# A feed-forward stage on one Trainium2 core: norms applied two steps later, a broadcast normalisation, and a second product that comes out features by nodes and is turned back

## The chip, the core and the metric

The kernel runs on one core of a Trainium2 chip: TensorE (PE) multiplies matrices and transposes, VectorE (DVE), ScalarE (ACT) and GpSimd (POOL) work on tiles, SyncE (SP) issues DMAs. The metric is the device time of one launch in microseconds, lower is better.

## The reference

Two graph layers over 100000 nodes of 128 features, each followed by a residual and a layer norm. The change lies in the last part of the second layer, which per node is

```python
h = _ln(conv + x, g1, b1)                       # conv + x: skipped + agg below
ffn = gelu(h @ Wf1 + bf1) @ Wf2 + bf2           # 128 -> 512 -> 128
out = _layernorm(x + _ln(ffn + h, g2, b2))
```

All values are float32. `_ln` subtracts the mean over the 128 features, multiplies by the inverse root of the variance, then scales by `g` and adds `b`.

## The kernel before

The kernel is a list of stages: a gather and segment sum for the first layer, its dense part, edge attention for the second layer, a join, and `nodes1`, the feed-forward stage. `nodes1` goes over 196 groups of 512 nodes (`NG`; the last group has 160). A tile of a group is 128 partitions by `T` = 4 rows of 128 features.

Each engine runs its own list, written by hand as `body(j, u)` for step n = 8j + u. `walk` unrolls the first 16 steps, loops over the middle, 8 steps a turn, and unrolls the rest. `back(j, u, lag)` names the group n - lag on which an operation works in step n, so a lag says how many steps late it comes. Semaphores carry the dependences, and the order within an engine is the order in the code.

The way of group g through the stage, with its lag: SyncE loads `xs`, `skips`, `ags` (lag 0). VectorE adds `y = skips + ags`, takes its statistics (0) and normalises it into `z` (1). TensorE turns `z` into `zT_p` (2). ScalarE makes `hT = g1 * zT + b1` (2). TensorE multiplies by `Wf1` into `lin1_p`, four banks (2); ScalarE applies gelu into `act_T` (2). TensorE multiplies by `Wf2` into `lin2_p`, nodes by features, on top of a bias product (4). GpSimd makes `zg = z * g1` (1) and VectorE adds `w = lin2_p + zg` and its statistics (5). ScalarE normalises `w` into `wn` (6), GpSimd scales it to `wg` (6), VectorE adds `res = wg + xb` and its statistics (7), where `xb = xs + b2n` is GpSimd's (0). ScalarE normalises `res` into `o` (8), and SyncE stores it (9).

The three norms share one set of small operations a step (`Norms`): VectorE's `norms_spread` (`gap`, `both`, `gap`, `spread`) makes the variances of `y`, `w` and `res` out of the statistics of this step, and GpSimd's `norms_root` makes `root`, `mean`, `rstd`, `shift`, 12 columns each. ScalarE's `norms_apply_act` uses the numbers of the step before, and so does VectorE for `z`:

```python
jb, ub, k = back(j, u, 1)
act.wait_ge(n.ready, k + 1)
...
for c in range(ta):
    last = dve.tensor_scalar(z[0:pa, s, c, :], y[0:pa, ua % 2, c, :],
                             norms.rstd[0:pa, ua, 0, c:c + 1],
                             norms.shift[0:pa, ua, 0, c:c + 1], ALU.mult, ALU.add)
```

In the profile, names are written without digits: `n_lin_p` is both `lin1_p` (written by L1619) and `lin2_p` (L1608, and L1029 for its bias), `Wf_s` both weights. A float32 matmul appears as two instructions.

Of the kernel before, what the change touches and what calls it, by code (L numbers as in the profile page):

```python
# [34 lines left out]
P = 128  # L35
# [11 lines left out]
AHEAD = 2  # L47
LN_EPS = 1e-5
# [49 lines left out]
def build(nc, x, src, dst, edge_attr, W1, gamma, beta, W2, b2, eps, Wq, bq, Wk, bk, Wv, bv, We, Wskip, bskip,  # L98
# [37 lines left out]
    with ExitStack() as ctx:  # L136
# [45 lines left out]
        bf2_3 = keep("bf2_3", [3, T, D], BF16)  # L182
# [3 lines left out]
        g1_row = keep("g1_row", [P, T, D])  # L186
# [12 lines left out]
        with ExitStack() as part:  # L199
# [42 lines left out]
            with nc.Block() as block:  # L242
                @block.sync
                def _(sp):
# [32 lines left out]
                def _(act):  # L277
# [3 lines left out]
                    def row(v):  # L281
# [7 lines left out]
                             (bias[:, 3, :], row(bf2)), (bias[:, 4, :], row(b1)),  # L289
                             (g1_col[:], col(g1)), (b1_col[:], col(b1)), (gamma_col[:], col(gamma)),  # L290
                             (beta_col[:], col(beta)), (eps1[:], row(eps).to_broadcast([P, 1]))]
                    for t in range(T):
                        loads.append((bf1_col[:, t:t + 1], col(bf1[t * D:(t + 1) * D])))
                        loads.append((g1_row[:, t, :], row(g1).to_broadcast([P, D])))
# [10 lines left out]
                    act.wait_ge(s_w, 16 * 38)  # L305
# [18 lines left out]
                def _(dve):  # L324
# [89 lines left out]
                def _(pe):  # L414
# [8 lines left out]
                    pe.wait_ge(s_w, 16 * 38)  # L423
# [14 lines left out]
        nodes1(nc, sem, NG, group, geometry, x1, skipped, agg, out, half, root_d, ident, Wf1_s, Wf2_s, onesB, bf2_3,  # L438
               g1_col, b1_col, bf1_col, g1_row, g2_row, b2n_row)
# [1089 lines left out]
def nodes1(nc, sem, NG, group, geometry, x1, skipped, agg, out, half, root_d, ident, Wf1_s, Wf2_s, onesB,  # L1529
           bf2_3, g1_col, b1_col, bf1_col, g1_row, g2_row, b2n_row):  # L1530
    F = FF // D
    with ExitStack() as part:
# [31 lines left out]
        with nc.Block() as block:  # L1564
            @block.sync
            def _(sp):
                def body(j, u):
# [9 lines left out]
                    jb, ub, gb = back(j, u, 9)  # L1577
# [5 lines left out]
                walk(sp, NG, 9, body)  # L1583
# [4 lines left out]
            def _(pe):  # L1588
                def body(j, u):
                    jb, ub, gb = back(j, u, 2)  # L1590
# [8 lines left out]
                    jb, ub, gb = back(j, u, 4)  # L1599
# [122 lines left out]
            def _(pool):  # L1722
                def body(j, u):
                    g = j * U + u
                    if works(g, NG):
                        p, t = geometry(g)
                        if late(j):
                            pool.wait_ge(r_ready, g - U + 1)
# [51 lines left out]
```

## Time and profile before

| | us |
|---|---|
| median of 3 runs | 5112.65 (5108.89 to 5113.44) |
| profiled execution, its own time | 5113.25 |
| its span, first to last instruction | 5111.5 |
| busy: TensorE, VectorE, ScalarE, GpSimd | 4034.4, 2839.0, 2247.7, 3905.9 |

`nodes1` starts at 3429 us and ends with the span. The busy table is an average over all stages, so it is read there by stretches: within that stage every row of the timeline recurs with each step, a little over 8 us apart.

### The profile page before, as it was taken

To read this page: it belongs to the slowest core of one execution; us is meant where nothing else is said; L and a number is where in the kernel's file an instruction comes from. 1 tells how busy PE (TensorE), PEld (TensorE's weight loads), DVE (VectorE), ACT (ScalarE), POOL (GpSimd) and SP (SyncE) were. 2 spreads that over 40 slices of the span, in tenths; PEclk is the share of its full clock that TensorE was granted. 3 is DMA by queue.
4 is the path that set the end of the run, shared out by engine and by line. 5 is a ranking of instruction groups with operands and counts; after the bars stand their busy time and mean duration, and the time that the engine had idled before them with its cause. 6 is when DMAs were issued, how large, how long until landed. Compare 5 with 4: busy or idle time off the path is not lost. (4 is left out here: it accounts for less than half of the span.)

```text
span 5111.5 us, 87563 instructions
## 1 busy us (share of the span) xinstructions
PE 4034.4 (79%) x24439; PEld 3123.3 (61%) x24439; DVE 2839.0 (56%) x8159; ACT 2247.7 (44%) x4505; POOL 3905.9 (76%) x4561
## 2 busy tenths in 40 slices
PE   1432222666999979888898898949999999999998
PEld 1432221555666668778787788836666666666665
DVE  2110000344999933333333333339999999999997
ACT  0100000000888833222222222217777777777777
POOL 2777777760999977777777777748888888888887
PEclk9665555898999989999989989969999999999999
DMA  7611111898888844443444434422333333333332
GB/s 257 247 49 45 45 45 57 295 327 270 279 286 287 287 130 132 125 122 121 121 121 122 121 121 124 125 90 87 127 127 124 123 123 123 126 128 123 123 123 89
DMA packets 453518, 753.75 MB, mean 147 GB/s; under 512 B 127146, under 2 KB 140552, under 8 KB 453420
## 3 DMA queue, kind: packets, MB, share of 16 engines
q1 hardware_dynamic: 355902, 571.88, 33.7%
q0 software_dynamic: 63168, 117.46, 8.1%
q10 hardware_dynamic: 34350, 63.23, 3.3%
q8 instruction: 46, 0.75, 0.1%
q14 instruction: 52, 0.43, 0.0%
HBM read 504.72 MB, written 259.46 MB: 150 GB/s over the span
## 5 line engine op out<-in xcount | busy, mean ns | idle before, releaser
L1619 PE MATMUL n_lin_p<-n_hT,Wf_s 128*128 128x512 f32 x1568 | 723.8, 605 | 41.4 <-ACT n_hT L1639 40.4
L1608 PE MATMUL n_lin_p<-Wf_s,n_act_T 128*128 128x128 f32 x6256 | 750.5, 279 | 0.0
L1608 PEld LDWEIGHTS n_lin_p<-Wf_s,n_act_T 128*128 128x128 f32 x6256 | 713.1, 192 | 44.3 <-issue 44.2
L821 POOL TENSOR_TENSOR n_norms_root<-n_norms_spread,half 128x12 f32<-128x12 f32 x203 | 532.7, 2624 | 102.3 <-DVE n_norms_spread L811 102.3
L665 PE MATMUL l_total<-l_rows,l_same 128*128 128x128 f32 x784 | 185.4, 412 | 515.1 <-issue 500.6
L1706 DVE TENSOR_SCALAR n_z<-n_y,n_norms_rstd,n_norms_shift 128x128 f32<-128x128 f32 (+1 forms) x782 | 554.0, 767 | 50.3 <-POOL n_norms_shift L827 50.1
L1653 ACT ACTIVATE n_act_T<-n_lin_p,bf_col 128x512 f32<-128x512 f32 (+1 forms) x784 | 533.6, 682 | 88.7 <-PE n_lin_p L1619 82.0
L449 POOL DMA_INDIRECT l_rows<-in_x,idx_cols x392 | 399.7, 1020 | 200.4 <-issue 200.4
L449 POOL DMA_INDIRECT e_xs<-x,e_idx x392 | 403.1, 1028 | 125.2 <-issue 117.3
L1619 PEld LDWEIGHTS n_lin_p<-n_hT,Wf_s 128*128 128x128 f32 x1568 | 283.1, 191 | 352.8 <-issue 303.2
L665 PEld LDWEIGHTS l_total<-l_rows,l_same 128*128 128x128 f32 x784 | 161.0, 305 | 549.7 <-issue 547.9
L444 POOL DMA_INDIRECT agg<-l_sums,idx_cols x392 | 401.8, 1025 | 119.5 <-issue 116.7
L1405 POOL DMA_INDIRECT e_xd<-x,e_idx x392 | 393.4, 1004 | 119.6 <-issue 119.6
L444 POOL DMA_INDIRECT agg<-e_att,e_idx x392 | 389.7, 994 | 124.2 <-issue 119.1
L835 ACT ACTIVATE n_wn<-n_w,n_norms_shift,n_norms_rstd 128x128 f32<-128x128 f32 (+1 forms) x782 | 322.2, 482 | 302.7 <-POOL n_norms_shift L827 302.7
L602 DVE TENSOR_TENSOR l_same<-l_spread,dst_cols 128x512 f32<-128x512 f32 x98 | 67.7, 691 | 691.6 <-PE l_spread L655 681.2
L592 ACT ACTIVATE l_sums<-l_total 128x512 f32<-128x512 f32 x98 | 58.5, 597 | 722.5 <-DMA agg<-l_sums,idx_cols 494.9
L1269 DVE TENSOR_TENSOR e_same<-e_wide,e_dst_f 128x512 f32<-128x512 f32 x98 | 67.8, 691 | 540.4 <-PE e_wide L1353 534.8
L685 PE MATMUL l_G<-l_h 128*128 128x129 f32 x1564 | 238.5, 302 | 138.8 <-DVE l_h L624 137.8
L1738 POOL TENSOR_TENSOR n_wg<-n_wn,g_row 128x512 f32<-128x512 f32 x196 | 248.8, 1269 | 106.0 <-ACT n_wn L835 106.0
L835 ACT ACTIVATE n_o<-n_res,n_norms_shift,n_norms_rstd 128x128 f32<-128x128 f32 (+1 forms) x782 | 319.8, 482 | 3.4 <-POOL n_norms_shift L827 3.4
L685 PEld LDWEIGHTS l_G<-l_h 128*128 128x128 f32 x1564 | 205.7, 207 | 171.9 <-DVE l_h L624 171.8
(234 smaller groups left out, 9812.0 us busy)
## 6 DMA issues: line engine op xcount, KB each, us to landing
n_agg<-agg SPq DMA_DIRECT2D x390, 256.0 KB, 3.5
l_x<-in_x SPq DMA_DIRECT2D x195, 256.0 KB, 4.1
l_agg<-agg SPq DMA_DIRECT2D x195, 256.0 KB, 4.0
n_x<-in_x SPq DMA_DIRECT2D x195, 256.0 KB
x<-n_o ACTq DMA_DIRECT2D x195, 256.0 KB
e_x_rows<-x SPq DMA_DIRECT2D x195, 256.0 KB
skipped<-e_skip SPq DMA_DIRECT2D x195, 256.0 KB, 3.4
n_x<-x SPq DMA_DIRECT2D x195, 256.0 KB, 2.7
```

Source lines behind the costliest of these rows:

```text
L444: return pool.indirect_dma_start(dram, bass.IndirectOffsetOnAxis(index, 0), rows, None, bounds_check=last_row, oob_is_err=False)
L449: return pool.indirect_dma_start(rows, None, dram, bass.IndirectOffsetOnAxis(index, 0), bounds_check=last_row)
L665: mm = pe.matmul(cols(total[:, b % 2])[:, t, :], same[:, b % 2, t, :], rows[:, b % S, t, :], start=True, stop=True)
L685: mm = pe.matmul(G[:, 0:D + 1], h[0:p, u % S, c, 0:D], h[0:p, u % S, c, :], start=first, stop=last)
L821: pool.tensor_tensor(n.root[:, u], n.spread[:, u], by_kind(half), ALU.pow).then_inc(n.root_ready, 1)
L835: last = act.activation(to[0:p, c, :], y[0:p, c, :], ACT.Identity, bias=n.shift[0:p, ub, kind, c:c + 1], scale=n.rstd[0:p, ub, kind, c:c + 1])
L1405: return pool.indirect_dma_start(rows, None, dram, bass.IndirectOffsetOnAxis(index, 0), bounds_check=last_row, oob_is_err=False)
L1608: mm = pe.matmul(lin2_p[0:p, ub % 2, c * D:(c + 1) * D], act_T[:, ub % 2, f, c * p:(c + 1) * p], Wf2_s[:, f, :], start=False, stop=(c == t ...
L1619: pe.matmul(lin1_p[:, f, 0:t * p], Wf1_s[:, f * D:(f + 1) * D], hT[:, ub % 2, 0:t * p], start=True, stop=True).then_inc(lin1_ready, 1)
L1653: act.activation(act_T[:, ub % 2, f, 0:t * p], lin1_p[:, f, 0:t * p], ACT.Gelu, bias=bf1_col[:, f:f + 1]).then_inc(gelu_ready, 1)
L1706: last = dve.tensor_scalar(z[0:pa, s, c, :], y[0:pa, ua % 2, c, :], norms.rstd[0:pa, ua, 0, c:c + 1], norms.shift[0:pa, ua, 0, c:c + 1], A ...
L1738: pool.tensor_tensor(wg[0:p, ub % 2, 0:t], wn[0:p, ub % 2, 0:t], g2_row[0:p, 0:t], ALU.mult).then_inc(wg_ready, 1)
```

## The change

The three norms' numbers are used two steps after they are made instead of one (`NORM_LAG`). `z` is made by two VectorE operations over the whole tile, with the numbers broadcast along the features: `zs = y * rstd` and `z = zs + shift`, with the statistics of `res` between them. The second product keeps the weights stationary and comes out features by nodes; its four parts wait for their gelu one by one. VectorE adds `bf2` and `hT` to it (`wT`), and TensorE turns the sum into `w_p`, nodes by features, from which the statistics and `wn` read. So `zg`, `g1_row` and the bias product fall away, with five of the loads and three of the copies in the setup. `lin2_p` has one buffer instead of two, `w_p` two, `hT` four instead of two. The lags become: `z` 2, `zT_p`, `hT`, `lin1_p` and gelu 3, `lin2_p` 5, `wT` and `w_p` 6, `wn` and `wg` 8, `res` 9, `o` 11, store 12, `xb` 4.

```diff
-    jb, ub, k = back(j, u, 1)
+    jb, ub, k = back(j, u, NORM_LAG)
...
-                        pe.wait_ge(gelu_ready, F * gb + F)
+                        if not isinstance(gb, int) or gb >= 1:
+                            pe.wait_ge(wT_ready, gb)
+                        for f in range(F):
+                            pe.wait_ge(gelu_ready, F * gb + f + 1)
+                            mm = pe.matmul(lin2_p[:, 0:t * p], Wf2_s[:, f, :], act_T[:, ub % 2, f, 0:t * p],
+                                           start=(f == 0), stop=(f == F - 1))
+                        mm.then_inc(lin2_ready, 1)
+                    jb, ub, gb = back(j, u, 6)
+                    if works(gb, NG):
+                        p, t = geometry(gb)
+                        pe.wait_ge(wT_ready, gb + 1)
                         if not isinstance(gb, int) or gb >= 2:
-                            pe.wait_ge(w_ready, gb - 1)
-                        add_bias(pe, lin2_p[0:p, ub % 2, 0:t * D], onesB, bf2_3, p, t)
+                            pe.wait_ge(wn_ready, gb - 1)
                         for c in range(t):
-                            for f in range(F):
-                                mm = pe.matmul(lin2_p[0:p, ub % 2, c * D:(c + 1) * D],
-                                               act_T[:, ub % 2, f, c * p:(c + 1) * p], Wf2_s[:, f, :],
-                                               start=False, stop=(c == t - 1 and f == F - 1))
-                        mm.then_inc(lin2_ready, 1)
+                            mm = pe.transpose(w_p[0:p, ub % 2, c * D:(c + 1) * D], wT[:, ub % 2, c * p:(c + 1) * p],
+                                              ident[:])
+                        mm.then_inc(w_ready, 1)
...
+                        dve.scalar_tensor_tensor(out=wT[:, ub % 2, 0:tb * pb], in0=lin2_p[:, 0:tb * pb],
+                                                 scalar=bf2_col[:], in1=hT[:, ub % S, 0:tb * pb],
+                                                 op0=ALU.add, op1=ALU.add).then_inc(wT_ready, 1)
...
-                        dve.tensor_tensor(w[0:pb, ub % 2, 0:tb], rows(lin2_p[:, ub % 2], pb, tb), zg[0:pb, ub % S, 0:tb],
-                                          ALU.add).then_inc(w_ready, 1)
...
+                        dve.tensor_tensor(zs[0:pa, ua % 2, 0:ta], y[0:pa, ua % S, 0:ta],
+                                          norms.rstd[0:pa, ua, 0, 0:ta].unsqueeze(2).to_broadcast([pa, ta, D]),
+                                          ALU.mult).then_inc(zs_ready, 1)
...
-                        for c in range(ta):
-                            last = dve.tensor_scalar(z[0:pa, s, c, :], y[0:pa, ua % 2, c, :],
-                                                     norms.rstd[0:pa, ua, 0, c:c + 1],
-                                                     norms.shift[0:pa, ua, 0, c:c + 1], ALU.mult, ALU.add)
-                        last.then_inc(z_ready, 1)
+                        dve.wait_ge(zs_ready, ga + 1)
+                        dve.tensor_tensor(z[0:pa, s, 0:ta], zs[0:pa, ua % 2, 0:ta],
+                                          norms.shift[0:pa, ua, 0, 0:ta].unsqueeze(2).to_broadcast([pa, ta, D]),
+                                          ALU.add).then_inc(z_ready, 1)
...
-                        pool.tensor_tensor(zg[0:p, s, 0:t], z[0:p, s, 0:t], g1_row[0:p, 0:t], ALU.mult)\
-                            .then_inc(zg_ready, 1)
```

One step of TensorE's list in the unrolled part of the stage, before, with the waits of each row behind it:

```order
L1597 MATMUL n_zT_p<-ident,n_z 128x128 [waits n1_hT_ready,n1_z_ready]
L1597 MATMUL n_zT_p<-ident,n_z 128x128 x3
L1029 MATMUL n_lin_p<-bf_3,onesB 128x512 [waits n1_w_ready,n1_gelu_ready]
L1608 MATMUL n_lin_p<-Wf_s,n_act_T 128x128 x16
L1619 MATMUL n_lin_p<-n_hT,Wf_s 128x512 [waits n1_gelu_ready,n1_hT_ready]
L1619 MATMUL n_lin_p<-n_hT,Wf_s 128x512 [waits n1_gelu_ready] x3
```

The same step now; L1603 is the second product, L1613 the turn of the sum, L1623 the first product:

```order
L1594 MATMUL n_zT_p<-ident,n_z 128x128 [waits n1_hT_ready,n1_z_ready]
L1594 MATMUL n_zT_p<-ident,n_z 128x128 x3
L1603 MATMUL n_lin_p<-n_act_T,Wf_s 128x512 [waits n1_gelu_ready,n1_wT_ready]
L1603 MATMUL n_lin_p<-n_act_T,Wf_s 128x512 [waits n1_gelu_ready] x3
L1613 MATMUL n_w_p<-ident,n_wT 128x128 [waits n1_wn_ready,n1_wT_ready]
L1613 MATMUL n_w_p<-ident,n_wT 128x128 x3
L1623 MATMUL n_lin_p<-n_hT,Wf_s 128x512 [waits n1_gelu_ready,n1_hT_ready]
L1623 MATMUL n_lin_p<-n_hT,Wf_s 128x512 [waits n1_gelu_ready] x3
```

The 16 small products and the bias became four wide ones, a second turn stands between the two products, and the second product waits for VectorE's `n_wT` of the group before.

One step of VectorE's list in the unrolled part before, from the residual to the small operations:

```order
L1675 TENSOR_TENSOR n_res<-n_wg,n_xb 128x512 [waits n1_o_ready,n1_xb_ready,n1_wg_ready]
L1684 TENSOR_TENSOR n_w<-n_lin_p,n_zg 128x512 [waits n1_wn_ready,n1_zg_ready,n1_lin2_ready]
L1689 TENSOR_TENSOR n_y<-n_skip,n_agg 128x512 [waits n1_rows_in4]
L797 BN_STATS n_norms_stat<-n_res 128x6 [waits n1_r_ready]
L797 BN_STATS n_norms_stat<-n_w 128x6 [waits n1_w_ready]
L1706 TENSOR_SCALAR n_z<-n_y,n_norms_rstd,n_norms_shift 128x128 [waits n1_norms_ready,n1_zg_ready,n1_zT_p_ready]
L1706 TENSOR_SCALAR n_z<-n_y,n_norms_rstd,n_norms_shift 128x128 x3
L797 BN_STATS n_norms_stat<-n_y 128x6 [waits n1_y_ready]
L805 TENSOR_TENSOR n_norms_gap<-n_norms_stat 128x12 [waits n1_norms_stat_ready]
```

The same step now (the three further statistics of each set are left out here as there):

```order
L1679 SCALAR_TENSOR_TENSOR n_wT<-n_lin_p,bf_col,n_hT 128x512 [waits n1_w_ready,n1_lin2_ready]
L1690 TENSOR_TENSOR n_res<-n_wg,n_xb 128x512 [waits n1_o_ready,n1_xb_ready,n1_wg_ready]
L1698 TENSOR_TENSOR n_y<-n_skip,n_agg 128x512 [waits n1_zs_ready,n1_rows_in5]
L1706 TENSOR_TENSOR n_zs<-n_y,n_norms_rstd 128x512 [waits n1_z_ready,n1_norms_ready]
L794 BN_STATS n_norms_stat<-n_res 128x6 [waits n1_r_ready]
L1718 TENSOR_TENSOR n_z<-n_zs,n_norms_shift 128x512 [waits n1_zs_ready,n1_zT_p_ready]
L794 BN_STATS n_norms_stat<-n_w_p 128x6 [waits n1_w_ready]
L794 BN_STATS n_norms_stat<-n_y 128x6 [waits n1_y_ready]
L802 TENSOR_TENSOR n_norms_gap<-n_norms_stat 128x12 [waits n1_norms_stat_ready]
```

The wait for the norms' numbers moved ahead of all statistics, the sum `n_wT` stands first in the step, and the statistics of the sum now wait for TensorE within the step.

## Rows read from the trace of the kernel before

**Rows 1.** busy time of each engine in three stretches of the stage

```profile
3441.35:3464.95 23.60, 19.87 (x71) 10.99 (x72) 14.95 (x48) 11.07 (x15) 18.07 (x20) 0.82 0.45 166
3464.95:5080.23 1615.28, 1575.81 (x8676) 1093.91 (x8675) 1546.40 (x4416) 1242.91 (x2489) 1338.77 (x1349) 1.00 0.36 121
5080.23:5111.50 31.27, 7.47 (x60) 6.60 (x58) 13.08 (x56) 16.24 (x42) 21.18 (x28) 0.68 0.14 53
```

**Rows 2.** chain of waits in ten steady steps, by line, and one piece

```profile
by line: POOL n_norms_root L821 28.5%; issue 19.0%; DVE n_z L1706 17.2%; POOL n_zg L1747 13.2%; DVE n_norms_stat L797 5.0%; POOL n_xb L1730 4.4%; POOL n_wg L1738 4.4%; POOL n_norms_mean L822 1.7%; POOL n_norms_rstd L824 1.7%; DVE n_w L1684 
...
4180.80 0.17 DVE n_z L1706
```

**Rows 3.** timeline, one turn: start, us, engine, line, what [idle before]

```profile
4177.20 2.74 POOL L821 TENSOR_TENSOR n_norms_root<-n_norms_spread,half 128x12 f32<-128x12 f32 x1 [0.52 <-DVE n_norms_spread L811]
...
4180.45 0.21 POOL L827 TENSOR_TENSOR n_norms_shift<-n_norms_mean,n_norms_rstd 128x12 f32<-128x12 f32 x1 [0.16 <-POOL n_norms_rstd L824]
4180.62 1.27 POOL L1730 TENSOR_TENSOR n_xb<-n_x,b2n_row 128x512 f32<-128x512 f32 x1
...
4180.80 2.97 DVE L1706 TENSOR_SCALAR n_z<-n_y,n_norms_rstd,n_norms_shift 128x128 f32<-128x128 f32 x4 [0.23 <-POOL n_norms_shift L827]
...
4183.69 0.86 DVE L797 BATCH_NORM_STATS2 n_norms_stat<-n_y 128x6 f32<-128x128 f32 x4
4183.93 1.27 POOL L1747 TENSOR_TENSOR n_zg<-n_z,g_row 128x512 f32<-128x512 f32 x1 [0.24 <-DVE n_z L1706]
...
4184.58 0.65 DVE L805 TENSOR_TENSOR n_norms_gap<-n_norms_stat 128x12 f32<-128x12 f32 x1
...
4185.73 2.74 POOL L821 TENSOR_TENSOR n_norms_root<-n_norms_spread,half 128x12 f32<-128x12 f32 x1 [0.53 <-DVE n_norms_spread L811]
```

**Rows 4.** TensorE's timeline in steady steps

```profile
4225.27 3.70 PE L1619 MATMUL n_lin_p<-n_hT,Wf_s 128*128 128x512 f32 x8 [0.17 <-ACT n_hT L1639]
4228.80 0.60 PE L1597 MATMUL n_zT_p<-ident,n_z 128*128 128x128 f32 x4
4229.34 0.39 PE L1029 MATMUL n_lin_p<-bf,onesB 3*128 3x512 bf16 x1
4229.65 3.84 PE L1608 MATMUL n_lin_p<-Wf_s,n_act_T 128*128 128x128 f32 x32
4233.33 3.67 PE L1619 MATMUL n_lin_p<-n_hT,Wf_s 128*128 128x512 f32 x8
4236.84 0.60 PE L1597 MATMUL n_zT_p<-ident,n_z 128*128 128x128 f32 x4
```

**Rows 5.** TensorE's timeline near the end

```profile
5040.01 3.61 PE L1619 MATMUL n_lin_p<-n_hT,Wf_s 128*128 128x512 f32 x8
5043.45 0.60 PE L1597 MATMUL n_zT_p<-ident,n_z 128*128 128x128 f32 x4
```

**Rows 6.** VectorE's groups in steady steps: busy, mean ns

```profile
L1684 DVE TENSOR_TENSOR n_w<-n_lin_p,n_zg 128x512 f32<-128x512 f32 x188 | 128.4, 683 | 0.0
L1689 DVE TENSOR_TENSOR n_y<-n_skip,n_agg 128x512 f32<-128x512 f32 x188 | 128.0, 681 | 0.0
```

**Rows 7.** VectorE's timeline in the first step

```profile
3436.18 0.18 DVE L805 TENSOR_TENSOR n_norms_gap<-n_norms_stat 128x12 f32<-128x12 f32 x1
...
3436.69 0.68 DVE L1689 TENSOR_TENSOR n_y<-n_skip,n_agg 128x512 f32<-128x512 f32 x1
```

**Rows 8.** waits in steady steps: us in total, times, longest

```profile
PEld n_lin_p L1619 <- issue: 297.2, 1118, 0.8
...
ACT n_act_T L1653 <- PE n_lin_p L1619: 72.7, 389, 4.1
```

**Rows 9.** timeline while the stage runs dry

```profile
5086.07 2.27 POOL L821 TENSOR_TENSOR n_norms_root<-n_norms_spread,half 128x12 f32<-128x12 f32 x1
...
5092.01 2.27 POOL L821 TENSOR_TENSOR n_norms_root<-n_norms_spread,half 128x12 f32<-128x12 f32 x1
```

**Rows 10.** SyncE's queue at the end of the setup

```profile
78.62 1.85 SPq L271 DMA_DIRECT2D bf<-part_b  x3
```

More of the change, by code:

```diff
@@ L288, in _ @@
                              (bias[:, 0, :], row(b2)), (bias[:, 1, :], row(bq)), (bias[:, 2, :], row(bskip)),
-                             (bias[:, 3, :], row(bf2)), (bias[:, 4, :], row(b1)),
+                             (bf2_col[:], col(bf2)),
                              (g1_col[:], col(g1)), (b1_col[:], col(b1)), (gamma_col[:], col(gamma)),
@@ L380, in _ @@
                     dve.tensor_copy(key_skip_i[:], key_skip[:]).then_inc(s_item, 1)
-                    dve.wait_ge(s_w, 16 * 38)
+                    dve.wait_ge(s_w, 16 * 33)
                     dve.tensor_scalar(eps1[:], eps1[:], 1.0, None, ALU.add).then_inc(s_v, 1)
-                    dve.tensor_tensor(bias[:, 3, :], bias[:, 3, :], bias[:, 4, :], ALU.add).then_inc(s_bp, 1)
-                    dve.wait_ge(s_bp, 1)
-                    left = bias[:, 0:4, :]
+                    left = bias[:, 0:3, :]
                     for r in range(3):
@@ L1589, in body @@
                 def body(j, u):
-                    jb, ub, gb = back(j, u, 2)
+                    jb, ub, gb = back(j, u, 3)
                     if works(gb, NG):
@@ L1636, in body @@
                         act.wait_ge(zT_p_ready, gb + 1)
-                        if not isinstance(gb, int) or gb >= 2:
-                            act.wait_ge(lin1_ready, F * gb - F)
-                        act.activation(hT[:, ub % 2, 0:t * p], zT_p[:, 0:t * p], ACT.Identity, bias=b1_col[:],
+                        r, s = turn_of(jb, ub)
+                        if late(r):
+                            act.wait_ge(lin1_ready, F * (gb - S + 1))
+                            act.wait_ge(wT_ready, gb - S + 1)
+                        act.activation(hT[:, s, 0:t * p], zT_p[:, 0:t * p], ACT.Identity, bias=b1_col[:],
                                        scale=g1_col[:]).then_inc(hT_ready, 1)
-                    jo, uo, go = back(j, u, 8)
+                    jo, uo, go = back(j, u, 11)
                     if works(go, NG):
@@ L1688, in body @@
                         dve.wait_ge(rows_in[u], (j + 1) * 48)
-                        dve.tensor_tensor(y[0:p, u % 2, 0:t], skips[0:p, u, 0:t], ags[0:p, u, 0:t], ALU.add)\
+                        r, s = turn_of(j, u)
+                        if late(r):
+                            dve.wait_ge(zs_ready, g - S + 1)
+                        dve.tensor_tensor(y[0:p, s, 0:t], skips[0:p, u, 0:t], ags[0:p, u, 0:t], ALU.add)\
                            .then_inc(y_ready, 1)
+                    ja, ua, ga = back(j, u, 2)
+                    if works(ga, NG):
+                        pa, ta = geometry(ga)
+                        dve.wait_ge(norms.ready, ga + 1)
+                        if not isinstance(ga, int) or ga >= 2:
+                            dve.wait_ge(z_ready, ga - 1)
+                        dve.tensor_tensor(zs[0:pa, ua % 2, 0:ta], y[0:pa, ua % S, 0:ta],
+                                          norms.rstd[0:pa, ua, 0, 0:ta].unsqueeze(2).to_broadcast([pa, ta, D]),
+                                          ALU.mult).then_inc(zs_ready, 1)
                     if works(gc, NG):
@@ L1723, in body @@
                 def body(j, u):
[L1724 to L1728, printed above, removed]
-                        pool.wait_ge(rows_in[u], (j + 1) * 48)
-                        pool.tensor_tensor(xb[0:p, u, 0:t], xs[0:p, u, 0:t], b2n_row[0:p, 0:t], ALU.add)\
+                    jb, ub, gb = back(j, u, 4)
+                    if works(gb, NG):
+                        p, t = geometry(gb)
+                        if late(jb):
+                            pool.wait_ge(r_ready, gb - U + 1)
+                        pool.wait_ge(rows_in[ub], (jb + 1) * 48)
+                        pool.tensor_tensor(xb[0:p, ub, 0:t], xs[0:p, ub, 0:t], b2n_row[0:p, 0:t], ALU.add)\
                             .then_inc(xb_ready, 1)
-                    jb, ub, gb = back(j, u, 6)
+                    jb, ub, gb = back(j, u, 8)
                     if works(gb, NG):
```

107 lines of the change are left out of this document (48 added, 59 removed).

## Prediction

> **What bounds the kernel now.** I read the busy table first, stage by stage. The change lies in the last stage, the feed-forward pass over 196 groups of 512 nodes. [rows 1] cuts it in three: the first three groups, 1615.28 us of steady steps, and 31.27 us of running dry. The steady window begins where the third group's first product ends and stops where the last group's begins, so it is 193 steps less one first product: (1615.3 + 3.6) / 193 = 8.39 us a step. In it TensorE is busy 1575.8 of 1615.3 us at a granted clock of 1.00 (the upper level, 2.4 GHz), VectorE 1546.4, GpSimd 1338.8, and DMA 36%. TensorE and VectorE both look full, so busy time does not decide.
>
> The chain of waits does. [rows 2] shows that it runs through GpSimd and VectorE: the square root 28.5%, the normalisation `n_z` 17.2%, `n_zg` 13.2%, and TensorE not among the leaders. [rows 3] is one turn of that ring. GpSimd starts the root at 4177.20, `n_norms_shift` starts at 4180.45, VectorE's `n_z` at 4180.80 takes 2.97 until 4183.77, statistics of the next `n_y` follow, `n_norms_gap` at 4184.58, and the next root starts at 4185.73: 8.53 us. It is a ring because group n's statistics stand behind group n-1's normalisation on VectorE, and that waits for n-1's root. Where this ring pauses, GpSimd's own list is the length: root 2.74 and three passes of 1.27 (`n_xb`, `n_wg`, `n_zg`) with small operations and signals between.
>
> In the same rows four `n_z` of 128 columns take 2.97, though the first of them takes 0.17 [rows 2]; `n_norms_gap`, 12 columns, takes 0.65 and ends at 4185.23, when `n_zg` ends (4185.20). VectorE's work is thus inflated by standing behind GpSimd.
>
> What TensorE needs by itself is in [rows 4], start to start: first product 3.53 (4225.27 to 4228.80), turn of `n_z` 0.54, bias 0.31, second product 3.68 (4229.65 to 4233.33, no wait behind it): 8.06. The missing 0.33 stands ahead of the first product, whose row names the wait: `n_hT`.
>
> **The change part by part.** A step on TensorE: the bias matmul (0.31) goes. The second product, 32 instructions of 128 columns, becomes 8 of 512 columns with the weights stationary, which is the first product's shape. [rows 4] price that at 3.53 and 3.51, [rows 5] at 3.44 where it follows without a pause; bounds 3.44 to 3.53 each. I take 3.50, near the in-loop rows. Turning the sum back adds four 128x128 transposes, 0.54 by the turn of `n_z`. New step: 2 x 3.50 + 2 x 0.54 = **8.08**, bounds 7.96 and 8.14. TensorE's own need is thus about unchanged: 0.31 + 0.18 saved and 0.03 on the first product, 0.54 added. What can be won is the waiting, 8.39 - 8.08 = 0.31.
>
> Does the waiting go? The new `n_z` uses a root made two steps ago, so the old ring is cut: root, root chain and `n_wn` have a whole step of slack. GpSimd loses `n_zg`: 8.4 - 1.27 leaves about 7.1, under 8.08. Of ScalarE, 1242.9 / 193 = 6.4 busy a step; `n_wn` now reads PSUM, for which I have no row of this operation. `n_w` (PSUM input) and `n_y` (SBUF only) cost VectorE 683 and 681 ns [rows 6], so I add nothing; ScalarE's 1.6 spare covers up to 0.4 for each of its four `n_wn`. The first product's `n_hT` now has the second product and the second turn (4.04 us) between it and its transposes; before it had bias and second product (3.99), but ScalarE stood late behind `n_wn`, which waited for this step's shift. That wait is what disappears.
>
> VectorE: `n_wT` 0.68 (as `n_w`, one PSUM input), `n_res`, `n_y`, `n_zs`, `n_z` at 0.68 each (as `n_y`), three sets of statistics at 0.86, and the four small operations 0.51 undisturbed, 3436.18 to 3436.69 [rows 7]: 6.5 a step. The two broadcast passes are 1.36; four `n_z` that nothing blocks would be less, but VectorE has 1.6 to spare, so this costs nothing unless blocked.
>
> A new ring appears. The second product has one PSUM buffer now, so it waits for VectorE's `n_wT` of the group before, which stands behind two sets of statistics and the small operations, and the first of those waits for the turned sum. Its length: second product 3.50, turn 0.54, signal about 0.2 (ScalarE waits 72.7 us in 389 waits for TensorE, [rows 8]), two statistics 1.72, small 0.51, `n_wT` 0.68: 7.1. Under 8.08 by nearly 1.0; if `n_wT` came later still, TensorE's whole list would queue behind the second product.
>
> SyncE loads eight groups ahead and its store moves by three steps as the output does; nothing of 1 MB a step comes nearer to a limit at 36%.
>
> The ends: in the first three groups TensorE idles 23.6 - 19.9 = 3.7 us [rows 1]; the longer lag frees GpSimd's root of `n_xb` and half of that should go: -2 (0 to -4). Running dry, the roots come 5.94 apart [rows 9]; without waiting for `n_wn` a step there is root 2.27, its small operations 0.7 (4177.20 to 4180.45 in [rows 3] less 2.74, and the shift's 0.2) and `n_wg` 1.27: 4.3 with a signal. From the last first product to the end now takes 31.3; with the lags 6 to 11 it is two GpSimd steps longer in count, seven of 4.3 and about 3 of fill and store: 33, so +2 (-3 to +6). The setup loses three DMA issues at its end, 1.85 us, on SyncE's queue [rows 10], with nothing behind them but the barrier: -1.9.
>
> Sum: 193 x (8.08 - 8.39) = -59.8, -2, +2, -1.9 = -61.7. The profiled execution took 5113.25 (span 5111.5), 0.6 above the median of 5112.65, so **5051**.
>
> **The rivals.** Forecast: TensorE sets the step at 7.96 to 8.14, 5024 to 5066 with the bounds of the ends: 0.67.
>
> *The new ring binds* (0.18). If each step's small operations stand behind a GpSimd pass, the ring grows by what `n_norms_gap` shows, 0.65 - 0.18 = 0.47, to at most a whole pass, 1.27: 7.6 to 8.4. Only above 8.08 does it show; the middle, 8.23, gives 193 x 0.16 = -31 and -1.9, so 5080. For it: GpSimd's passes follow the root by 3.4 us and last until about 6.5 us after it, and the small operations come 7 to 8 us after it. Against: that order clears by about a microsecond.
>
> *Nothing gained* (0.06). TensorE pays for the extra switches. A weight load that follows a wait stands open: 297.2 us in 1118 waits, 0.27 each [rows 8]. If the second turn and the new start of the second product each expose 0.16, the step is 8.39 again: 5111 with the ends. Against: [rows 5] has no such gap where data is ready.
>
> *VectorE becomes the bound, slower* (0.09). Its two new operations each read two SBUF tensors. [rows 3] show such an operation, `n_norms_gap`, held until GpSimd's pass ends. `n_z` now loses 2.97 - 0.68 = 2.29 a step in this way (0.68 is four at 0.17, [rows 2]). If `n_res`, `n_y`, `n_zs`, `n_z` lost as much to the two passes left, VectorE's step is 6.5 + 2.3 = 8.8: 193 x 0.42 = +81, so 5192 with the ends. It decides once more than 8.39 - 6.5 = 1.9 of the passes' 2.54 is lost. Against: `n_z` lost it because it and `n_xb` were let go by the same shift (4180.62 and 4180.80); the new `n_z` is not, and the statistics, 2.6 us, run beside `n_zg` undisturbed (4183.69, 0.86). The Trainium skill, "SBUF — State Buffer", section "Who interferes with whom", says that a VectorE instruction with two SBUF inputs contends with a GpSimd instruction that reads SBUF and that the later one fully blocks; by that rule all four of those operations are exposed and the broadcast form does not escape, while `n_wT` with its PSUM input does. The rows on `n_norms_gap` agree with it.
>
> **The numbers.** Likeliest 5051. Range 5024 to 5092: the forecast's bounds and most of the ring's (8.29 a step gives 5092), about 0.82. Its own range is 5024 to 5066. A measurement of this kernel tells about 0.2%, 10 us, from no change: faster 0.85, same 0.06, slower 0.09.
>
> **What would show it.** First-product starts 8.08 apart in steady steps and no `n_hT` label; second product 3.4 to 3.5; the second turn 0.54; GpSimd waiting for `n_norms_spread` by about 1 us; VectorE waiting for the turned sum; a chain that runs through TensorE. Wrong if `n_wT` is named ahead of the second product (the ring), if `n_z` or `n_zs` are far over 0.69 (the blocked passes), or if the products' switches show gaps (nothing gained).

## The result, and the profile after

| | before | after |
|---|---|---|
| median | 5112.65 us | 4986.48 us (4985.51 to 4988.48, 5 runs) |
| ratio | | 0.9752, interval 0.9739 to 0.9766 |
| span of the profiled execution | 5111.5 us | 4985.2 us |
| steady step | 8.39 us | 7.744 us |

Faster by 126 us; 62 were forecast, and the time lies below the stated range of 5024 to 5092. TensorE sets the step as forecast, but the step is 7.744 us where the forecast had 8.08 and its bounds 7.96 to 8.14.

The same three stretches as in [rows 1], of the changed kernel: us, then the busy time of TensorE, its weight loads, VectorE, ScalarE and GpSimd, the granted clock, DMA share and GB/s.

```profile
3437.19:3460.79 23.60, 19.11 (x46) 8.89 (x47) 17.04 (x49) 10.96 (x15) 20.60 (x26) 0.78 0.68 235
3460.79:4951.72 1490.93, 1490.93 (x4622) 735.55 (x4621) 1324.12 (x4007) 1209.69 (x2478) 1112.86 (x1151) 1.00 0.39 130
4951.72:4985.20 33.48, 7.60 (x36) 4.67 (x34) 17.63 (x73) 19.88 (x53) 25.89 (x34) 0.72 0.18 66
```

TensorE is now busy for the whole steady stretch, 1490.93 of 1490.93 us. Counted as before the step is (1490.93 + 3.6) / 193 = 7.744.

The chain of waits over the same kind of stretch as [rows 2], by line:

```profile
by line: PE n_lin_p L1603 45.4%; PE n_lin_p L1623 43.9%; PE n_w_p L1613 5.6%; PE n_zT_p L1594 5.6%
```

Square root, `n_z` and `n_zg` are gone from it: only the two products (L1603 second, L1623 first) and the two turns are left.

TensorE's timeline, which answers to [rows 4] (start, us, engine, line, what, and in brackets an idle time ahead of it):

```profile
4181.35 3.60 PE L1603 MATMUL n_lin_p<-n_act_T,Wf_s 128*128 128x512 f32 x8
4184.79 0.60 PE L1613 MATMUL n_w_p<-ident,n_wT 128*128 128x128 f32 x4
4185.23 3.60 PE L1623 MATMUL n_lin_p<-n_hT,Wf_s 128*128 128x512 f32 x8
4188.66 0.60 PE L1594 MATMUL n_zT_p<-ident,n_z 128*128 128x128 f32 x4
4189.10 3.60 PE L1603 MATMUL n_lin_p<-n_act_T,Wf_s 128*128 128x512 f32 x8
```

Start to start: second product 3.44, turn of the sum 0.44, first product 3.43, turn of `n_z` 0.44. No row names a wait; the `n_hT` label of [rows 4] is gone.

VectorE and GpSimd in the same step, which answers to [rows 3]:

```profile
4183.01 1.26 POOL L1744 TENSOR_TENSOR n_xb<-n_x,b2n_row 128x512 f32<-128x512 f32 x1
...
4183.14 1.67 DVE L1718 TENSOR_TENSOR n_z<-n_zs,n_norms_shift 128x512 f32<-128x512 f32 x1
...
4185.43 0.89 DVE L794 BATCH_NORM_STATS2 n_norms_stat<-n_w_p 128x6 f32<-128x128 f32 x4 [0.61 <-PE n_w_p L1613]
...
4187.12 0.18 DVE L802 TENSOR_TENSOR n_norms_gap<-n_norms_stat 128x12 f32<-128x12 f32 x1
...
4187.63 0.75 DVE L1679 SCALAR_TENSOR_TENSOR n_wT<-n_lin_p,bf_col,n_hT 128x512 f32<-128x512 f32 x1
4187.79 2.27 POOL L818 TENSOR_TENSOR n_norms_root<-n_norms_spread,half 128x12 f32<-128x12 f32 x1 [1.84 <-DVE n_norms_spread L808]
```

Four things are to be seen. `n_norms_gap` is back at 0.18 (0.65 in [rows 3]). GpSimd stands idle 1.84 ahead of its root, VectorE 0.61 ahead of the turned sum: both have time to spare. `n_wT` ends at 4188.38 and the second product that needs its buffer starts at 4189.10, so the new ring clears by 0.72. And `n_z` takes 1.67, not 0.68: it starts 0.13 behind `n_xb` and ends 0.54 after that pass (4184.27), so it is held for most of it. `n_wg`, which comes next on GpSimd at 4184.23 while `n_z` still runs, is held in its turn: 1.65 on average over the steady steps, where each of GpSimd's passes took 1.27 before.

Groups over the steady steps, with mean ns of one, which answers to [rows 6]:

```profile
L818 POOL TENSOR_TENSOR n_norms_root<-n_norms_spread,half 128x12 f32<-128x12 f32 x192 | 436.4, 2273 | 344.2 <-DVE n_norms_spread L808 344.2
...
L1718 DVE TENSOR_TENSOR n_z<-n_zs,n_norms_shift 128x512 f32<-128x512 f32 x191 | 292.2, 1530 | 0.2
...
L1679 DVE SCALAR_TENSOR_TENSOR n_wT<-n_lin_p,bf_col,n_hT 128x512 f32<-128x512 f32 x192 | 144.1, 750 | 9.3 <-issue 8.5
L1706 DVE TENSOR_TENSOR n_zs<-n_y,n_norms_rstd 128x512 f32<-128x512 f32 x191 | 130.1, 681 | 0.0
```

Of the two broadcast passes `n_zs` is at the forecast 0.68, and `n_z` at 1.53 on average.

**Where 126 us came from.** The profiled spans differ by 126.3. Steady steps: 193 x (8.388 - 7.744) = 124.3 less. From the stage's first load to the third group's first product -3.1 (32.15 to 29.01). Running dry +2.2 (31.27 to 33.48). The stage begins 1.0 earlier (3429.20 to 3428.18). Together -126.2.

### The profile page after: what moved, and what is told of

The parts are those of the page before. It is cut to its first block and busy times, and to the rows that moved or that the text cites. A ratio compares the mean times of both kernels' runs of the same rounds, so it can differ in the third digit from the quotient of the medians.

```text
span 4985.2 us, 79782 instructions
## 1 busy us (share of the span) xinstructions
PE 3959.0 (79%) x20337; PEld 2768.3 (56%) x20337; DVE 2625.0 (53%) x7776; ACT 2217.9 (44%) x4505; POOL 3686.8 (74%) x4373
## 5 line engine op out<-in xcount | busy, mean ns | idle before, releaser
L818 POOL TENSOR_TENSOR n_norms_root<-n_norms_spread,half 128x12 f32<-128x12 f32 x205 | 467.2, 2279 | 357.4 <-DVE n_norms_spread L808 357.4
L1623 PE MATMUL n_lin_p<-n_hT,Wf_s 128*128 128x512 f32 x1568 | 706.1, 593 | 1.9 <-ACT n_hT L1645 1.9
L1603 PE MATMUL n_lin_p<-n_act_T,Wf_s 128*128 128x512 f32 x1568 | 703.3, 591 | 3.5 <-DVE n_wT L1679 3.5
L1623 PEld LDWEIGHTS n_lin_p<-n_hT,Wf_s 128*128 128x128 f32 x1568 | 283.5, 191 | 284.4 <-issue 281.9
L1603 PEld LDWEIGHTS n_lin_p<-n_act_T,Wf_s 128*128 128x128 f32 x1568 | 282.3, 190 | 283.7 <-issue 279.5
L1752 POOL TENSOR_TENSOR n_wg<-n_wn,g_row 128x512 f32<-128x512 f32 x196 | 321.2, 1639 | 0.1
L1718 DVE TENSOR_TENSOR n_z<-n_zs,n_norms_shift 128x512 f32<-128x512 f32 x196 | 295.7, 1509 | 0.5
L960 ACT ACTIVATE n_hT<-n_turned 128x512 f32<-128x512 f32 x196 | 113.0, 576 | 410.4 <-PE n_turned L999 410.4
```

What stands on the lines that cost most here:

```text
L818: pool.tensor_tensor(n.root[:, u], n.spread[:, u], by_kind(half), ALU.pow).then_inc(n.root_ready, 1)
L1603: mm = pe.matmul(lin2_p[:, 0:t * p], Wf2_s[:, f, :], act_T[:, ub % 2, f, 0:t * p], start=(f == 0), stop=(f == F - 1))
L1623: pe.matmul(lin1_p[:, f, 0:t * p], Wf1_s[:, f * D:(f + 1) * D], hT[:, ub % S, 0:t * p], start=True, stop=True).then_inc(lin1_ready, 1)
L1718: dve.tensor_tensor(z[0:pa, s, 0:ta], zs[0:pa, ua % 2, 0:ta], norms.shift[0:pa, ua, 0, 0:ta].unsqueeze(2).to_broadcast([pa, ta, D]), ALU.a ...
L1752: pool.tensor_tensor(wg[0:p, ub % 2, 0:t], wn[0:p, ub % 2, 0:t], g2_row[0:p, 0:t], ALU.mult).then_inc(wg_ready, 1)
```

## The experiments

The kernel before ran beside every group of these: 5112.07 beside the first four, 5111.08 beside e5 and e6, 5109.77 beside the last three. Ratios are to it.

**e1: the bias product back in, on the changed kernel.** It has the shape of the 3-row product of [rows 4]; the second product overwrites what it writes, so it costs time and leaves the output as it is. (The rest of the edit only hands the stage the two tiles.)

```diff
                             pe.wait_ge(wT_ready, gb)
+                        pe.matmul(lin2_p[0:p, 0:t * D], onesB[:, 0:p], bq_3[:, 0:t].rearrange("r t d -> r (t d)"),
+                                  start=True, stop=True)
                         for f in range(F):
```

> The changed kernel with a bias product (3 rows of weights, 512 columns, bf16) put back on TensorE after the first turn; the second product overwrites what it writes, so the output is the same. Theory: TensorE sets every step of the changed kernel, 7.745 us (two products of 3.44, two turns of 0.435), and the 0.10 that I charged to the turn in the kernel before (0.54 up to the bias) is the bias product's own start, its weight load standing open. Then the step grows by 0.31 + 0.10 = 0.41 to 8.16, the turn up to the bias takes 0.53 to 0.54 again, and the time is 4986 + 195 x 0.41 = 5066. Rival: the bias costs only its 0.31 from start to start, step 8.06, time 5047. Second rival: there is slack on TensorE, time under 5000.

Measured 5087.44 (5085.94 to 5088.61), ratio 0.9953 (0.9936 to 0.9969): 101 us over the changed kernel. The step went from 7.744 to 8.255, by 0.51. The theory had 0.41 (5066), the rivals less: none held, as the tenth behind the bias product was in none of them. TensorE's timeline of e1:

```profile
4188.45 0.60 PE L1594 MATMUL n_zT_p<-ident,n_z 128*128 128x128 f32 x4
4188.98 0.38 PE L1601 MATMUL n_lin_p<-bq,onesB 3*128 3x512 bf16 x1
4189.30 3.70 PE L1605 MATMUL n_lin_p<-n_act_T,Wf_s 128*128 128x512 f32 x8
4192.83 0.60 PE L1615 MATMUL n_w_p<-ident,n_wT 128*128 128x128 f32 x4
4193.27 3.60 PE L1625 MATMUL n_lin_p<-n_hT,Wf_s 128*128 128x512 f32 x8
...
4197.24 0.38 PE L1601 MATMUL n_lin_p<-bq,onesB 3*128 3x512 bf16 x1
4197.55 0.70 PE L1605 MATMUL n_lin_p<-n_act_T,Wf_s 128*128 128x512 f32 x1
```

The same turn of four takes 0.53 where the bias product follows it (4188.45 to 4188.98) and 0.44 where a product of 128 rows does (4192.83 to 4193.27). The second product takes 3.53 behind the bias, 3.44 without it. So the bias product costs 0.10 ahead of it, 0.31 from its start to the next one's, and 0.10 behind that: 0.51. The weight loads of e1 show where the tenths are:

```profile
4193.16 0.30 PEld L1625 LDWEIGHTS n_lin_p<-n_hT,Wf_s 128*128 128x128 f32 x2
...
4197.23 0.09 PEld L1601 LDWEIGHTS n_lin_p<-bq,onesB 3*128 3x128 bf16 x1 [0.17 <-issue]
4197.55 0.30 PEld L1605 LDWEIGHTS n_lin_p<-n_act_T,Wf_s 128*128 128x128 f32 x2 [0.23 <-issue]
```

The first product's load starts 0.11 ahead of its matmul (4193.27), under the turn. The bias product's load and the one behind it start with their own matmuls (4197.24, 4197.55), so nothing covers them: below, such a load is called open. The Trainium skill, "TensorE: Matmul & The Clock Gate", section "Architectural detail: the array is 16× 32×32, not 1× 128×128", says that TensorE's queue can pull a weight load ahead of matmuls in flight. The first of these rows agrees; the other two show a product of 3 rows where it did not happen.

**e7: the same place, a 3-row product in float32**, to see whether the change of type opens the loads.

```diff
+                        pe.matmul(lin2_p[:, 0:t * p], Wf1_s[0:3, 0:D], hT[0:3, ub % S, 0:t * p], start=True, stop=True)
```

> As e1_bias_back, but the extra product is float32 like its neighbours (3 rows of weights, 512 columns, overwritten by the second product; the output is the same). In e1 a bias product of 0.31 cost 0.51 a step: 0.10 ahead of it and 0.10 behind it, where its own weight load and the next one start only with their matmuls instead of ahead of them. Theory: the loads are late because of the change of type between neighbours; a float32 product then costs only its stream, a quarter of 3.44, 0.86: step 8.60, time 4986 + 195 x 0.86 = 5154. Rival: they are late because the weights have 3 rows only; then 0.86 + 0.20: step 8.81, time 5193.

Measured 5229.54 (5229.00 to 5231.91), ratio 1.0235 (1.0218 to 1.0252): 243 us over the changed kernel, 1.25 a step.

```profile
4187.73 0.60 PE L1594 MATMUL n_zT_p<-ident,n_z 128*128 128x128 f32 x4
4188.27 1.12 PE L1601 MATMUL n_lin_p<-n_hT,Wf_s 3*128 3x512 f32 x2
4189.32 3.70 PE L1604 MATMUL n_lin_p<-n_act_T,Wf_s 128*128 128x512 f32 x8
4192.85 0.60 PE L1614 MATMUL n_w_p<-ident,n_wT 128*128 128x128 f32 x4
...
4188.26 0.29 PEld L1601 LDWEIGHTS n_lin_p<-n_hT,Wf_s 3*128 3x128 f32 x2 [0.17 <-issue]
4189.31 0.30 PEld L1604 LDWEIGHTS n_lin_p<-n_act_T,Wf_s 128*128 128x128 f32 x2 [0.76 <-ACT n_act_T L1660]
```

The tenths ahead and behind are there without a change of type (turn 0.54, second product 3.53), so that theory (5154) falls; the rival on the 3 rows named the right thing and was too small (5193). Two instructions of this product take 1.05, where two of the 128-row products take 0.86 (3.44 / 4). Its two loads run from 4188.26 to 4188.55 and its instructions start at 4188.27 and 4188.80, so the first load is open and the second is not; the next product's load (4189.31) is open again. Two open loads thus cost 1.25 - 0.86 = 0.39, about 0.1 ahead of each and 0.1 behind it. What the open loads go with is the 3 rows; why, these runs don't say.

**e2: the turn of `n_z` done twice**, which measures four turns by themselves.

```diff
-                        for c in range(t):
+                        for c in list(range(t)) * 2:
```

> The changed kernel with the turn of z done twice in each step (eight transposes instead of four, the same output). It prices a turn by itself. Theory: four transposes add 0.435 to a step that TensorE sets: step 8.18, time 4986 + 195 x 0.435 = 5071. Rival (the price that the prediction took): 0.54, step 8.29, time 5092. Second rival, slack on TensorE: under 5000.

Measured 5072.97 (5072.71 to 5075.64), ratio 0.9926 (0.9910 to 0.9943), 86.5 us over the changed kernel, as the theory had it.

```profile
4190.47 1.04 PE L1594 MATMUL n_zT_p<-ident,n_z 128*128 128x128 f32 x8
4191.34 3.60 PE L1603 MATMUL n_lin_p<-n_act_T,Wf_s 128*128 128x512 f32 x8
```

Eight turns take 0.87, so four cost 0.435; 0.54 was a turn and an open load.

**e4: the lags alone, on the kernel before.** Norms two steps later, `n_y` with a deeper ring of buffers, every lag behind them moved as in the change; products, `n_z` by four, bias and `n_zg` as before.

```diff
-    jb, ub, k = back(j, u, 1)
+    jb, ub, k = back(j, u, NORM_LAG)
...
-        y, z = sb("n1_y", [P, 2, T, D]), sb("n1_z", [P, S, T, D])
+        y, z = sb("n1_y", [P, S, T, D]), sb("n1_z", [P, S, T, D])
```

> The kernel before with only the lags changed (norms two steps later, all lags as in the changed kernel, z still by four operations, bias, small second product and zg kept). Theory: with the ring cut TensorE sets the step at 3.44 + 0.53 + 0.31 + 3.68 = 7.97, time 5113 - 193 x 0.42 = 5032. Rival: GpSimd's list with three passes, and z blocked by them, keeps the step near 8.39: 5100 to 5120.

Measured 5079.66 (5077.59 to 5083.11), ratio 0.9940 (0.9923 to 0.9956): between the two, 32 us faster than before, and neither expectation held. VectorE and TensorE of e4:

```profile
4179.34 3.11 DVE L1710 TENSOR_SCALAR n_z<-n_y,n_norms_rstd,n_norms_shift 128x128 f32<-128x128 f32 x4
...
4199.01 0.65 PE L1598 MATMUL n_zT_p<-ident,n_z 128*128 128x128 f32 x4 [0.22 <-DVE n_z L1710]
```

The ring through the root is cut, but `n_z` by four still begins with GpSimd's `n_xb` (4179.36 in this trace) and takes 3.11, and now the turn waits for it. The chain in steady steps is VectorE's: `n_z` has 35.6% of it, the statistics 29.6%.

**e8: the lags and the broadcast `n_z`**, with VectorE's list in the order of the change; second product, bias and `n_zg` as before. On e4 (a part; `n_zs` ahead of it is left out):

```diff
-                        for c in range(ta):
-                            last = dve.tensor_scalar(z[0:pa, s, c, :], y[0:pa, ua % S, c, :],
...
+                        dve.tensor_tensor(z[0:pa, s, 0:ta], zs[0:pa, ua % 2, 0:ta],
+                                          norms.shift[0:pa, ua, 0, 0:ta].unsqueeze(2).to_broadcast([pa, ta, D]),
+                                          ALU.add).then_inc(z_ready, 1)
```

> The lags of e4_lags_alone and the broadcast z, with the second product, bias, zg and w of the kernel before. It tells what the wide product and the turn back add to the two other parts. Theory: z no longer comes late (in e4 TensorE waits for it), so TensorE sets the step at 3.44 + 0.54 + 0.31 + 3.68 = 7.97: time 5113 - 193 x 0.42 - 2 = 5030. Rival: GpSimd's third pass still blocks VectorE and z, and the step stays at e4's 8.2: 5075 to 5085.

Measured 5029.28 (5026.08 to 5029.60), ratio 0.9840 (0.9823 to 0.9856), as the theory had it. The chain of e8 in steady steps is TensorE's; below it are TensorE's timeline and the mean of `n_z`:

```profile
by line: PE n_lin_p L1610 47.2%; PE n_lin_p L1621 43.4%; PE n_zT_p L1599 5.6%; PE n_lin_p L1030 4.1%
...
4183.19 3.60 PE L1621 MATMUL n_lin_p<-n_hT,Wf_s 128*128 128x512 f32 x8
4186.62 0.60 PE L1599 MATMUL n_zT_p<-ident,n_z 128*128 128x128 f32 x4
4187.15 0.38 PE L1030 MATMUL n_lin_p<-bf,onesB 3*128 3x512 bf16 x1
4187.47 3.84 PE L1610 MATMUL n_lin_p<-Wf_s,n_act_T 128*128 128x128 f32 x32
4191.14 3.60 PE L1621 MATMUL n_lin_p<-n_hT,Wf_s 128*128 128x512 f32 x8
...
L1715 DVE TENSOR_TENSOR n_z<-n_zs,n_norms_shift 128x512 f32<-128x512 f32 x186 | 132.5, 712 | 0.3
```

Its step, 7.956 (3.44 + 0.53 + 0.31 + 3.68), is what the old set of products needs without any wait. That is 0.43 under the 8.388 before, and 0.21 over the 7.744 of the change. `n_z` takes 0.71 here, not the 3.11 of e4 nor the 1.53 of the changed kernel. What GpSimd's passes hold in this run is the small operations instead: the first `n_norms_gap` takes 0.93 on average, where the changed kernel has 0.18 (one of them, from 4186.46, ends at 4187.26, when `n_wg` does, at 4187.22).

**e9: e8 without the bias product.** It leaves the bias out of the sum, so its output is not the reference's; it prices the layout alone.

```diff
-                        add_bias(pe, lin2_p[0:p, ub % 2, 0:t * D], onesB, bf2_3, p, t)
-                                               start=False, stop=(c == t - 1 and f == F - 1))
+                                               start=(f == 0), stop=(f == F - 1))
```

> e8_lags_broadcast without the bias product: it leaves out the bias b1 + bf2 of the sum, so what it prices is the layout alone, nodes by features without a turn back against the wide product with one. Theory: TensorE's step is 3.44 + 0.435 + 3.68 = 7.55, below the changed kernel's 7.745, and if TensorE sets it the time is 4986 - 195 x 0.19 = 4949. Rival: at that length GpSimd with three passes or VectorE behind them sets the step, 7.75 to 8.2: 4985 to 5075.

Measured 5024.14 (5023.65 to 5025.02), ratio 0.9832 (0.9816 to 0.9849): 5 us under e8, not the 80 of the theory (4949); the rival, 4985 to 5075, held. With `n_zg` still there, VectorE is next: the chain in steady steps runs through its operations, with the statistics at 29.3%. Its small operations, GpSimd's passes and TensorE's turn in e9:

```profile
4189.48 1.27 POOL L1748 TENSOR_TENSOR n_wg<-n_wn,g_row 128x512 f32<-128x512 f32 x1
...
4189.81 0.98 DVE L806 TENSOR_TENSOR n_norms_gap<-n_norms_stat 128x12 f32<-128x12 f32 x1
4190.71 1.31 DVE L807 TENSOR_TENSOR n_norms_both<-n_norms_stat 128x24 f32<-128x24 f32 x1
...
4190.71 1.27 POOL L1757 TENSOR_TENSOR n_zg<-n_z,g_row 128x512 f32<-128x512 f32 x1
...
4196.23 0.66 PE L1599 MATMUL n_zT_p<-ident,n_z 128*128 128x128 f32 x4 [0.29 <-DVE n_z L1714]
```

Two operations of 12 and 24 columns last until `n_wg` and `n_zg` end, 2.29 together where [rows 7] has 0.18 for one; `n_z` is late, and the turn waits. So dropping the bias alone pays almost nothing. The change drops `n_zg` as well, which writing the product features by nodes allows: `n_hT` and the bias ride in `n_wT`. That `n_zg` is what keeps e9 slow is argued from these rows; no run here drops it by itself.

**e3: the changed kernel with the norms one step later, as before.**

```diff
-NORM_LAG = 2
+NORM_LAG = 1
```

and every lag behind it as before (TensorE 2, 4 and 5, ScalarE 2, 6 and 8, VectorE 1, 5 and 7, GpSimd 6, the store 9).

> The changed kernel with the norms applied one step later again, all lags as before the change, everything else of the change kept. Theory: the ring of root, normalisation and statistics comes back and is longer than TensorE's 7.745: root to shift 3.2, zs 0.68 (up to 1.27 more when it is let go with GpSimd's pass), statistics 0.86, z 0.68, two statistics 1.7, small operations 0.6, signals 0.2: 7.9 without blocking, 9.2 with one pass blocked; I expect 8.3 to 9.2, 5080 to 5260. Rival: the wide product and the fallen zg alone make the gain, the step stays at 7.75, time 4975 to 4990.

Measured 5151.32 (5150.96 to 5154.04), ratio 1.0080 (1.0063 to 1.0096): slower than before, as the theory had it. TensorE and VectorE of e3:

```profile
4193.87 1.74 DVE L1706 TENSOR_TENSOR n_zs<-n_y,n_norms_rstd 128x512 f32<-128x512 f32 x1 [1.23 <-POOL n_norms_shift L824]
...
4196.18 3.69 PE L1623 MATMUL n_lin_p<-n_hT,Wf_s 128*128 128x512 f32 x8 [0.47 <-ACT n_hT L1645]
```

The ring is back: VectorE waits 1.23 for this step's shift, and then `n_zs`, let go with `n_xb` (4193.79 in this trace), is held to 1.74.

**e5: the changed kernel with `n_z` by four again.**

```diff
+                        for c in range(ta):
+                            last = dve.tensor_scalar(z[0:pa, s, c, :], y[0:pa, ua % S, c, :],
+                                                     norms.rstd[0:pa, ua, 0, c:c + 1],
+                                                     norms.shift[0:pa, ua, 0, c:c + 1], ALU.mult, ALU.add)
```

> The changed kernel with z made by four operations of 128 columns again (scale and shift in one), at the place of the second broadcast pass. Theory: VectorE has about 0.6 us of waiting for the turned sum and n_wT comes 0.7 ahead of its use, so blocking of up to 1.3 us a step is covered: 4980 to 4995, no change. Rival: the four operations are blocked by both GpSimd passes, as before the change (2.97 us), statistics and n_wT come late and TensorE waits 0.2 to 1.0 a step: 5025 to 5180.

Measured 5033.00 (5031.78 to 5038.28), ratio 0.9846 (0.9829 to 0.9862): 47 us over the changed kernel. I expected no change; the rival was right.

```profile
4182.64 3.70 PE L1603 MATMUL n_lin_p<-n_act_T,Wf_s 128*128 128x512 f32 x8 [0.48 <-DVE n_wT L1679]
...
4184.40 3.02 DVE L1713 TENSOR_SCALAR n_z<-n_y,n_norms_rstd,n_norms_shift 128x128 f32<-128x128 f32 x4
```

Four `n_z` take 3.02 where `n_zs` and `n_z` take 0.68 + 1.53 = 2.21. The 0.8 uses up the 0.72 by which the new ring cleared, and in 145 of 179 steady steps of the trace the second product starts late: the rival of the prediction on this ring, brought about by one operation.

**e6: ScalarE's `n_hT` moved behind `n_o`**, which makes the first product wait.

```diff
+                        norms_apply_act(act, norms, 2, o[:, s], res[:, s], po, to, j, u, o_ready)
                     jb, ub, gb = back(j, u, 3)
...
-                        norms_apply_act(act, norms, 2, o[:, s], res[:, s], po, to, j, u, o_ready)
```

> The changed kernel with ScalarE's hT behind its o instead of ahead of it. It makes the first product wait, to see what a wait costs beyond its length. Theory: hT ends about 1.66 later, 0.3 after the first product would start; since gelu, wn, o and hT then follow each other behind the first product, a ring of 3.5 + 0.2 + 0.7 + 1.5 + 1.6 + 0.8 + 0.1 = 8.4 sets the step: 5113; and the first product, which waits, takes 3.53 from start to start instead of 3.44. Rival: only the 0.3 is lost, step 8.05, 5045, and the product stays 3.44.

Measured 5059.30 (5058.51 to 5060.70), ratio 0.9898 (0.9882 to 0.9915): 73 us over the changed kernel, and neither 5113 nor 5045. I had mis-sized ScalarE's ring: start to start the last gelu, `n_wn` and `n_o` take 0.59, 1.37 and 1.53 in this trace, where I had put the lengths of their rows, 0.7, 1.5 and 1.6. The ring itself is there: the chain runs through the first product (45.9%), `n_o`, `n_wn` and `n_hT`.

```profile
4186.13 0.60 PE L1613 MATMUL n_w_p<-ident,n_wT 128*128 128x128 f32 x4
4186.86 3.69 PE L1623 MATMUL n_lin_p<-n_hT,Wf_s 128*128 128x512 f32 x8
4190.39 0.60 PE L1594 MATMUL n_zT_p<-ident,n_z 128*128 128x128 f32 x4
```

Its step, 8.13, still says something of use: 0.29 of waiting (0.73 from the turn to the product, less 0.44) costs 0.39, since a product that waited takes 3.53, not 3.44. That is the first product's 3.53 in [rows 4], where the row names a wait.

## Why the prediction was right in direction and wrong in size

- **The bound now**: right. The ring through root and `n_z` held the step. With the lags and the broadcast form, and the old products (e8), TensorE's chain is alone and the step falls to 7.956.
- **The change cuts the ring**: right for the whole; e4 shows that the lags alone do not do it (32 us), e3 that the rest without the lags is slower than before (39 us).
- **The new step, 2 x 3.50 + 2 x 0.54 = 8.08**: this term failed. Measured: 2 x 3.44 + 2 x 0.435 = 7.75. The turns give 0.21 of the difference, the products 0.12; over 193 steps the 0.336 is 65 us, which is the miss (5051 to 4986).
- **0.54 for a turn, taken for both ends of the bounds**: the mistake that cost the range. In [rows 4] the turn stands ahead of the bias product, and 0.10 of the distance between their starts is the bias product's open load (e1, e2). [rows 4] had a lower bound that I passed over: the second product's 32 instructions of 128 columns take 3.68, so 0.115 each and 0.46 for four. With it the lower bound would have been 7.80: nearer, and still over the 7.744. (The stated 5024 and 5066 also leave out part of the bounds of the ends: all together they give 5021 and 5069.)
- **3.50 for a product**: [rows 5] had the right value, 3.44, without a pause. The 3.53 is a product behind a wait, as in e6. The 3.51 names no wait, but its first load starts at 4233.30, only 0.03 ahead of it, just behind the end of `n_hT` (4233.17); with 0.11 ahead, as in e1, it takes 3.44. In the second product's place e1 has 3.53, behind the bias. The new loop has none of these. Of the 3.51 product, from the kernel before:

```profile
4232.41 0.76 ACT L1639 ACTIVATE n_hT<-n_zT_p,b_col,g_col 128x512 f32<-128x512 f32 x1
...
4233.30 0.30 PEld L1619 LDWEIGHTS n_lin_p<-n_hT,Wf_s 128*128 128x128 f32 x2
```

- **"TensorE's own need is about unchanged; what can be won is the waiting, 0.31"**: wrong in both halves. The old need was 7.956, not 8.06, so the waiting was worth 8.388 - 7.956 = 0.43, 83 us (e8 gained 80). And the exchange of products lowers the need by another 0.21, 41 us: the bias gives 0.51 (not 0.31), the second product 3.57 in e9 (4188.77 to 4192.34 in its trace) against 3.44 gives 0.13, the second turn takes 0.435.
- **The new ring**: right. Its terms add up to 7.15; measured are 7.744 - 0.72 = 7.02 to the end of `n_wT`, without the signal back to TensorE, which is 0.13 in e5 where the ring binds. It does not bind, but e5 shows how near it is.
- **VectorE becomes the bound**: did not come. `n_z` is held by `n_xb`, 1.53 against 0.68, so 0.85 a step of the 1.9 from which it decides. The Trainium skill, "SBUF — State Buffer", section "Who interferes with whom", says that of a VectorE instruction with two SBUF inputs and a GpSimd instruction that reads SBUF the later is blocked; the rows agree for `n_z`, with its 1.67 against 0.68, and `n_wT` with its PSUM input stays at 0.75. The prediction named `n_z` far over 0.69 as a sign that it is wrong: the sign came, and VectorE's spare time covered it: 7.744 - 6.5 = 1.2 of it at the new step, not 1.6. In e4, e5 and e9 the chain does run through VectorE.
- **GpSimd**: forecast to wait about 1 us, and waits 1.84 in the row above. Its list was 7.744 - 1.84 = 5.9, not 7.1: the 8.4 that I took it from held waits of 0.52 and 0.24 [rows 3], and the root takes 2.27, not 2.74.
- **The ends**: fill -3.1 (forecast -2, within 0 to -4), running dry +2.2 (+2), start of the stage -1.0 (-1.9: the first issue behind the setup starts 2.45 earlier, but the stages between give 1.4 of it back). The +2 is in part luck: the forecast had seven roots 4.3 apart, and they come 6.41 to 2.85 apart, 4.29 on average. What gave the fill its -3.1 was not taken apart.
- **Nothing gained, by more switches**: did not come. A product that follows a turn without a wait shows no gap, and its load is already in. The 0.27 that this rival took from [rows 8] is no open load: the changed kernel has 275.4 us in 1152 such waits of the same product, 0.24 each, between loads of one product while TensorE is busy all the time.

## What to carry to other kernels

The distance between the starts of two different operations on TensorE holds the uncovered part of the next one's weight load, so price an operation from a place where another kind follows, and take both bounds from independent rows. Beyond its own length a product of 3 rows between the large ones cost 0.2 us in e1, and a short wait ahead of a large product 0.1 in e6. Cutting a ring gains only until the next limit, here the operations that another engine holds up: the lags gave 32 us, lags and broadcast together 81, all with the product's layout 126, and the last two without the lags lost 39.

## What the runs showed of the hardware that was not expected

- Beside a product of 3 rows its own first weight load and the next product's start only with their matmuls: bf16, 512 columns, 0.51 a step for 0.31 of its own (e1); float32, 1.25 (e7).
- A wait of 0.29 ahead of a product costs 0.39 (e6).
- Which operation is held changes with the order: by GpSimd's passes `n_z` is held in the changed kernel (1.53 on average, 0.18 for `n_norms_gap`), and `n_norms_gap` in e8 (0.93, with `n_z` at 0.71).
- GpSimd's root of 12 columns takes 2.27 on average in the seven kernels where `n_wT`, with a PSUM input, stands beside its start (changed, e1 to e3, e5 to e7), and 2.63 to 2.65 in the four where `n_res`, with two SBUF inputs, starts ahead of it (before, e4, e8, e9). In e8's trace alone both lengths occur: 2.27 in the 23 steady steps where no VectorE operation runs as the root starts (4180.62 is one), 2.65 to 2.75 in the 156 where `n_res` does (the root at 4188.80 takes 2.74, with `n_res` from 4188.72). So it goes with `n_res`; no run moved `n_res` by itself.
